# A gated cross-attention with a routed expert layer: the attention stage rewritten as 32 written-out steps of one batch

## The diff under test

The attention stage is written anew on all engines. What it does:

- `blocks`, with its hardware loop, is gone. Every engine's program has its steps written out, one batch per step, with constant addresses and wait values, and the additions to a semaphore that set instructions apart are left out in this stage.
- The scores by query and their maxima run two batches ahead of the exponentials instead of one. The maxima are transposed as f32 and split into two bf16 parts after that, not before.
- The transposed heads get a bank of their own (`HB`); before they shared `PVB` with the weighted values. `HB` also takes the router's scores and the positions, which were in `SB[1]`. For this one bank (`PR`) takes all projections, after each other; before there were two.
- The bias of the values and that of the output become one row, `bop = bv @ Wo + bo`, which a product with a row of ones adds in `project_out`. VectorE's addition in `values` becomes a copy on ScalarE, and GpSimd's `add_bias` goes.
- `keep_warm` multiplies a tile of ones with itself, 128 x 512 in bf16; nothing reads the result. It runs 24 times at the start, 12 times before the first step, and twice per step from batch 1 on, into `HB`.
- At the start the constants come in two pieces, some of them on ScalarE's queue, and ScalarE's queue also stacks the first chunk's keys.

The diff, cut to its core:

```diff
-        def blocks(eng, body):
-            body(0)
-            with eng.Fori(1, B // 8 - 1) as j:
-                body(j)
-            body(B // 8 - 1)
...
-        SB, STB, PVB, SMALL, PA, PB = bank[0:2], bank[2:4], bank[4], bank[5], bank[6], bank[7]
-        heads_ps = PVB[:, :].rearrange("p (h d) -> p h d", h=NH)
-        mT_ps = SMALL[0:2 * NH, 256:320].bitcast(BF16)
+        SB, STB, PVB, SMALL, HB, PR = bank[0:2], bank[2:4], bank[4], bank[5], bank[6], bank[7]
+        PB = PR
+        heads_ps = HB[:, :].rearrange("p (h d) -> p h d", h=NH)
+        mT_ps = SMALL[0:NH, 256:384]
...
         @block.scalar
+            def values(n, ps):
+                act.wait_ge(pe_v, n + 1)
+                if n >= 2:
+                    act.wait_ge(pe_pv, 16 * (n - 1))
+                nc.scalar.activation(v9[:, n % 2, :, :, 0:DK], ps[:, :].rearrange("p (k h d) -> p k h d", k=CH, h=NH),
+                                     ACT.Copy).then_inc(a_v, 1)
...
         @block.vector
+            def maximum_high(b):
+                dve.wait_ge(pe_mT, b + 1)
+                if b >= 2:
+                    dve.wait_ge(m_in[b % 2], 32 * (b // 2))
+                nc.vector.tensor_copy(mTs[:, b % 2, 0, :], mT_ps).then_inc(d_mh, 1)
+
+            def maximum_low(b):
+                dve.wait_ge(d_mh, b + 1)
+                nc.vector.tensor_tensor(mTs[:, b % 2, 1, :], mT_ps, mTs[:, b % 2, 0, :], ALU.subtract).then_inc(d_mT, 1)
...
         @block.tensor
+            def keep_warm(ps, n):
+                for _ in range(n):
+                    mm(ps[:, :], warm[:, 0:128], warm[:, :], start=True, stop=True)
...
-                mm(SMALL[:, D:2 * D], onT[:, :], wo_sb[:, :], start=True, stop=True).then_inc(pe_o, 1)
+                mm(SMALL[:, D:2 * D], ones[0:1, :], bop[:, :], start=True, stop=False)
+                mm(SMALL[:, D:2 * D], onT[:, :], wo_sb[:, :], start=False, stop=True).then_inc(pe_o, 1)
...
+            for b in range(B + CH + 1):
+                c, u = b // CH, b % CH
+                if real(b):
+                    scores_by_key(b, 0)
+                    scores_by_key(b, 1)
+                if real(b + 2):
+                    scores(b + 2, 0)
+                if real(b + 1):
+                    transpose_maximum(b + 1)
+                if real(b - 1):
+                    heads_by_query(b - 1)
+                if real(b + 2):
+                    scores(b + 2, 1)
+                if real(b):
+                    weighted_values(b, 0)
+                    scores_by_key(b, 2)
+                if u == 0 and there(c + 1):
+                    project_v(c + 1, PR)
+                if u == 1 and there(c + 2):
+                    transposes_x(c + 2, PR)
+                if u == 2 and there(c + 2):
+                    project_q(c + 2, PR)
+                if u == 3 and there(c + 2):
+                    project_k(c + 2, PR)
+                if real(b):
+                    weighted_values(b, 1)
+                    scores_by_key(b, 3)
+                if real(b + 2):
+                    scores(b + 2, 2)
+                if real(b - 1):
+                    transpose_attended(b - 1)
+                if real(b + 2):
+                    scores(b + 2, 3)
+                if real(b):
+                    weighted_values(b, 2)
+                    if b:
+                        keep_warm(HB, 2)
+                if real(b - 1):
+                    project_out(b - 1)
+                if u == 0 and there(c - 2):
+                    positions(c - 2, b)
+                if u == 1 and there(c + 2):
+                    transposes_ctx(c + 2, PR)
+                if u == 2 and there(c - 1):
+                    transpose_rows(c - 1)
+                if u == 3 and there(c - 1):
+                    router(c - 1, b)
+                if real(b):
+                    weighted_values(b, 3)
```

More of the change, by code:

```diff
@@ L261, in stack_third, with load_x @@
[L261 to L282, removed]
+            def load_x(n):
+                sp.dma_start(x_sb[:, CH * n:CH * (n + 1), :], x[CH * n:CH * (n + 1), :, :].rearrange("b s d -> s b d"))\
+                    .then_inc(x_in[n % 4], 16)
@@ new lines, in stack_free, with stack_q_high, stack_q_low, stack_k_high @@
+            def stack_free(n):
+                if n >= 2:
+                    sp.wait_ge(pe_st, 16 * (n - 1))
+            def stack_q_high(n):
+                sp.wait_ge(a_hq, n + 1)
+                stack(n, 0, (0, 1, 2))
+            def stack_q_low(n):
+                sp.wait_ge(a_mq, n + 1)
+                stack(n, 0, (3, 4))
+                sp.wait_ge(p_lq, n + 1)
+                stack(n, 0, (5,))
+            def stack_k_high(n):
+                sp.wait_ge(a_hk, n + 1)
+                stack(n, 1, (0, 3, 5))
@@ new lines, in stack_k_low, with maxima @@
+            def stack_k_low(n):
+                sp.wait_ge(a_mk, n + 1)
+                stack(n, 1, (1, 4))
+                sp.wait_ge(p_lk, n + 1)
+                stack(n, 1, (2,))
+            def maxima(b):
+                sp.wait_ge(d_mT, b + 1)
+                t0 = (b % CH) * S
+                for part in range(NMAX):
+                    row = ROWS + part
+                    sp.dma_start(qs[row:128:64, b // CH % 2, :, t0:t0 + S], mTs[:, b % 2, part, :])\
+                        .then_inc(m_in[b % 2], 16)
@@ L315, in ffn_weights @@
                                  wdn[128 * n:128 * n + rows_n, :].rearrange("p (e w) -> p e w", e=E)).then_inc(wf_in, 16)
[L317 to L336, removed]
+            for b in range(B):
+                c, u = b // CH, b % CH
+                if u == 0 and there(c + 1):
+                    stack_free(c + 1)
+                    stack_q_high(c + 1)
+                if u == 2 and there(c + 4):
+                    load_x(c + 4)
+                    load_ctx(c + 4)
+                if real(b + 1):
+                    maxima(b + 1)
+                if u == 0 and there(c + 1):
+                    stack_q_low(c + 1)
+                    stack_k_high(c + 1)
+                if u == 1 and there(c + 1):
+                    stack_k_low(c + 1)
+                if 8 <= b < 8 + E:
+                    ffn_weights(b - 8)
             sp.wait_ge(d_nt, 1)
@@ L452, in _ @@
             pool.wait_ge(zeroed, 4)
-            rotate_k(0, 0)
-            power(0, 1)
+            pool.wait_ge(c_in, 16 * NW0)
+            rotate_k(0)
+            power(1)
+            low(0, 0)
+            low(0, 1)
+            rotate_k(1)
+            power(2)
             nc.gpsimd.memset(qs[:, 1, :, :].bitcast(U32), 0).then_inc(zeroed, 1)
             nc.gpsimd.memset(ks[:, 1, :, :].bitcast(U32), 0x3F803F80).then_inc(zeroed, 1)
-            low(0, 0, 0)
-            low(0, 0, 1)
-            rotate_k(0, 1)
@@ L493, in _ @@
-            blocks(pool, body)
-            J = B // 8 - 1
-            power2(J, 1)
-            scatter(J, 0, range(CH))
-            scatter(J, 1, range(CH))
+            low(1, 0)
+            for b in range(B):
+                c, u = b // CH, b % CH
+                if u == 0:
+                    if there(c + 1):
+                        low(c + 1, 1)
+                    if there(c - 3):
+                        scatter(c - 3, (2, 3))
+                if u == 1 and there(c - 1):
+                    power2(c - 1)
+                if u == 2:
+                    if there(c + 2):
+                        rotate_k(c + 2)
+                    if there(c - 2):
+                        scatter(c - 2, (0,))
+                if u == 3:
+                    if there(c + 2):
+                        low(c + 2, 0)
+                    if there(c + 3):
+                        power(c + 3)
+                    if there(c - 2):
+                        scatter(c - 2, (1,))
@@ L499, in send @@
+            scatter(NCH - 3, (2, 3))
+            power2(NCH - 1)
+            scatter(NCH - 2, range(CH))
+            scatter(NCH - 1, range(CH))
             def send(q):
@@ new lines, in high, with middle @@
+            def high(n, t, ps):
+                if n:
+                    act.wait_ge(stack_in[(n - 1) % 2], STACKED * ((n - 1) // 2 + 1))
+                act.wait_ge((pe_q, pe_k)[t], n + 1)
+                nc.scalar.activation(parts[:, t, 0, :], ps[:, :], ACT.Identity, bias=bqk_sb[:, t:t + 1])\
+                    .then_inc((a_hq, a_hk)[t], 1)
+            def middle(n, t):
+                act.wait_ge((d_rq, d_rk)[t], n + 1)
+                nc.scalar.activation(parts[:, t, 1, :], r1[:, t, :], ACT.Copy).then_inc((a_mq, a_mk)[t], 1)
@@ L571, in attended, with rows @@
                 act.wait_ge(pe_aT, b + 1)
-                if counts(b):
+                if b:
                     act.wait_ge(pe_o, b)
                 nc.scalar.activation(onT[:, :], SMALL[:, 0:D], ACT.Copy).then_inc(a_aT, 1)
-            def rows(j, cc):
-                c = 2 * j + cc
+            def rows(c, batches):
                 act.wait_ge(d_sc2, c + 1)
-                act.wait_ge(scattered[cc], 16 + 128 * j)
```

(200 more changed lines are left out.)

839 lines of the change are left out of this document (261 added, 578 removed).

## What the kernel has to compute

```python
def attn(q, k, v):                                  # q = layernorm(x), k = v = ctx
    q, k = rope(q), rope(k)
    Q, K, V = heads(q @ Wq.T + bq), heads(k @ Wk.T + bk), heads(v @ Wv.T + bv)
    p = softmax(einsum('bhqd,bhkd->bhqk', Q, K) / sqrt(8))
    return merge(einsum('bhqk,bhkd->bhqd', p, V)) @ Wo.T + bo
x = x + tanh(g_xattn) * attn(layernorm(x), ctx, ctx)
def ffn(h):
    xn = rms_norm(h, norm_scale)
    scores = xn @ w_router.T                        # 8 experts
    ids = top_k(scores, 2); c = softmax(scores)[ids]
    val, gate = split(xn @ w_up[e].T)               # 2 x 352
    return sum over ids of c * ((val * silu(gate)) @ w_down[e].T) + h
x = x + tanh(g_ffn) * ffn(layernorm(x))
```

## Where the time went without the edit

| | |
|---|---|
| time, median of 3 runs | 592.36 us (588.79 to 595.04) |
| the profiled execution's own time | 588.87 us |
| its span | 586.8 us |
| TensorE busy | 441.8 us (75%) |
| VectorE busy | 314.6 us (54%) |
| ScalarE busy | 258.8 us (44%) |
| GpSimd busy | 211.1 us (36%) |
| mean granted TensorE clock | 0.784 of full speed |
| instructions | 13,510 |

### Its profile

The page is one execution under the profiler, slowest core; times in us unless marked ns, Lnnn a source line. Parts: engine busy times, 40 slices in busy tenths (PEclk is TensorE's granted clock), DMA queues, the critical chain, the costliest instruction groups (busy, mean ns, idle before and its releaser), DMA issues.

```text
span 586.8 us, 13510 instructions
## 1 busy us (share of the span) xinstructions
PE 441.8 (75%) x3718; PEld 294.6 (50%) x3719; DVE 314.6 (54%) x1157; ACT 258.8 (44%) x570; POOL 211.1 (36%) x205
## 2 busy tenths in 40 slices
PE   1567888868857788778879684249999999999910
PEld 1234555445434454454445352127877877777810
DVE  3456587646646645646646343315555555555525
ACT  2324466444444444544443252115555555555500
POOL 2822223442442532522430602623434434433420
PEclk9869698956968956956855555559999999999975
DMA  4425245710411311310310100222222221211039
GB/s 137 106 72 133 74 123 152 181 52 5 130 52 40 100 46 36 100 46 1 96 52 2 39 3 10 69 69 63 59 56 57 54 56 52 57 54 52 26 127 303
DMA packets 53308, 43.19 MB, mean 74 GB/s; under 512 B 7647, under 2 KB 49889, under 8 KB 53265
## 3 DMA queue, kind: packets, MB, share of 16 engines
q1 hardware_dynamic: 48272, 33.77, 21.2%
q0 software_dynamic: 4416, 8.63, 4.6%
q10 hardware_dynamic: 576, 0.27, 0.2%
HBM read 18.58 MB, written 11.75 MB: 52 GB/s over the span
## 4 chain that ended last, share of the span: by engine, by line
PE 57%; issue 18%; DVE 7%; DMA 5%; POOL 5%; ACT 3%; SPq 1%; another core or an unknown queue 1%; DVEq 0%; POOLq 0%; ACTq 0%
PE bank L1432 9%; PE bank L1410 8%; PE bank L1412 7%; PE bank L1242 4%; PE bank L1422 4%; PE bank L1197 4%; POOL slots_dram L435 4%; PE bank L1229 3%; PE bank L1198 3%; PE bank L1251 3%; PE bank L1216 2%; PE bank L1270 2%; DMA yl<-result_dram 2%; PE bank L1402 1%
## 5 line engine op out<-in xcount | busy, mean ns | idle before, releaser
L559 ACT ACTIVATE pt<-bank 128x512 f32<-128x512 f32 x128 | 75.6, 596 | 76.5 <-PE bank L1229 67.6
L504 POOL DMA_INDIRECT result_dram<-ys,yi x72 | 70.4, 978 | 107.8 <-ACT ys L686 103.6
L778 DVE TENSOR_REDUCE nmx<-bank 128x4 f32<-128x512 f32 x128 | 85.1, 679 | 29.5 <-remote 12.3
L435 POOL DMA_INDIRECT slots_dram<-xr,slu x64 | 62.2, 972 | 20.3 <-issue 17.7
L1242 PE MATMUL bank<-pt,v 128*9 128x128 f32 x1024 | 59.8, 330 | 10.4 <-issue 6.8
L1432 PEld LDWEIGHTS bank<-wf_sb,hT 128*128 128x128 f32 (+1 forms) x432 | 56.9, 190 | 21.1 <-issue 16.9
L1128 DVE TENSOR_TENSOR hh<-sg,bank 128x352 f32<-128x352 f32 x72 | 37.5, 521 | 55.9 <-PE bank L1412 45.5
L1432 PE MATMUL bank<-wf_sb,hT 128*128 (+1 forms) x432 | 60.8, 277 | 2.0 <-DVE hT L1138 1.8
L1216 PE MATMUL bank<-ks,qs 62*128 62x128 bf16 x512 | 49.3, 258 | 14.9 <-DVE tp L908 5.5
L1410 PE MATMUL bank<-wf_sb,xT 128*128 x144 | 56.1, 472 | 0.0
L1412 PE MATMUL bank<-wf_sb,xT 128*128 x144 | 55.0, 464 | 0.0
(11 more groups left out here) (149 smaller groups left out, 759.5 us busy)
## 6 DMA issues: line engine op xcount, KB each, us to landing
qs<-parts SPq DMA_DIRECT2D x48, 128.0 KB
ks<-parts SPq DMA_DIRECT2D x48, 128.0 KB
xs<-slots_dram SPq DMA_DIRECT2D x72, 66.0 KB
yl<-result_dram SPq DMA_DIRECT2D x8, 512.0 KB, 5.8
wf_sb<-in_wup SPq DMA_DIRECT2D x8, 352.0 KB, 3.5
x_sb<-in_x SPq DMA_DIRECT2D x8, 256.0 KB, 3.0
ctx_sb<-in_ctx_in SPq DMA_DIRECT2D x8, 256.0 KB, 3.8
out<-x_sb SPq DMA_DIRECT2D x8, 256.0 KB, 4.5
```

The source lines that it names most:

```text
L435: nc.gpsimd.indirect_dma_start(out=slots_dram, out_offset=bass.IndirectOffsetOnAxis(ap=slu[:, cc, k, kk:kk + 1], axis=0), in_=xr[:, cc, k, ...
L504: nc.gpsimd.indirect_dma_start(out=result_dram, out_offset=bass.IndirectOffsetOnAxis(ap=yi[:, r:r + 1], axis=0), in_=ys[:, r, :], in_offse ...
L559: nc.scalar.activation(pt[:, 4 * g:4 * g + 4, :], STB[g % 2][:, :].rearrange("p (h s) -> p h s", h=4), ACT.Exp, scale=SCORE_SCALE).then_in ...
L778: nc.vector.tensor_reduce(nmx[:, at:at + 4], SB[g % 2][:, :].rearrange("p (h s) -> p h s", h=4), AX.X, ALU.max, negate=True).then_inc(d_ma ...
```

## Measured

Faster: a run takes 2.4% less time than it did.

The changed kernel takes 576.28 us (median of 10 runs, 567.5 to 582.05) against 593.0 us for the kernel before beside it (10 runs, 582.3 to 596.79). The ratio is 0.9756, with a 95% interval from 0.9653 to 0.986: faster by 1.4 to 3.5%, where 9% was forecast. The ratio is taken from the faster runs of each kernel alone, so it is not the quotient of the medians (0.972).

The account below looks back on a forecast made before the run. The prediction took TensorE's program order to set the attention stage's pace, with occasional waits. From 592.4 us it took 42.5 for the loop and 25 for waits, last chunks and start, and added 12 for constant pairs: 537 us, range 510 to 562.

Parts of the forecast that it names:

- the step with the largest gain in the sum: Attention stage: writing out the hardware loop brings its four chunks from 43.4 to 32.8 us each, saving 42.5 us.
- 25 us estimated for fewer waits, the last chunks and the start: Attention stage: earlier maxima, own bank for transposed heads, bias inside projection, values on ScalarE; with the start, 25 us saved.
- The pairs of constant products, 12 to 20 us, with 12 in the sum: Attention steps on TensorE: 31 pairs, 0.40 us each at high clock, 0.65 at low, add 12 to 20 us.
- The strongest way to the other side: Attention stage: clock stays 0.50, stacking waits add 2 us, chunks take 40.6 us; about 600 us; slower by over 1%: 0.07.

## Afterwards

### Why the prediction was right about the direction and wrong about the size

The direction was right: with 2.4% the kernel is faster. The size was not: 537 us were forecast, with a range from 510 to 562 us, and 576.3 us were measured. The right direction was in part luck, since the step with the largest gain in the sum failed. The new order also turned the scatters of a chunk from two groups of four into two, two and four, which the prediction did not consider; with all eight in one row the changed kernel took 588.4 us (ratio 0.9926, interval 0.9871 to 0.9981), so little of its gain was left. How much of the 2.4% comes from that new order was not separated.

**The main cause of the measured outcome.** The middle chunks of the attention stage, those during which rows of earlier chunks are scattered into slots, are paced by these scatters of GpSimd wherever four or more of them run back to back, and the change left four of each chunk's eight standing so. During a group of four, results of TensorE reached VectorE and ScalarE late, and these mostly stood still for 2.4 to 4.1 us; TensorE ran partly idle, and its granted clock fell to 0.50 within the group or just behind it. The slower work is the larger part of the price. With the scatters spread two to a step, three middle chunks took 107.9 us instead of 121.4: TensorE's idle time was the same (10.5 against 10.6 us), while its busy time for the same products fell from 110.8 to 97.4 us, at a clock of 0.91 to 1.00 instead of 0.79 to 0.83. That the interrupted work is what lowers the clock is read from their order in time and was not tested by itself. The number of scatters is the same in all these kernels; only how they stand differs. In the changed kernel (two, two and four over three steps) a middle chunk takes 40 to 41 us and the kernel 576.3 us. With the scatters spread two to a step it took 34 to 38 us and 557.4 us, with all eight in one row 44 us and 588.4 us. The same spread in the kernel before, with its loop written out, brought it from 584.1 to 568.2 us, though there only the first middle chunk reached the pace of the chunk ahead of it; in the later ones the pairs ran together again.

**The step that failed: "If the four looped chunks run like the first two, that takes away 4 x 10.6 = 42.5 us".** The chunks inside the hardware loop were slower by 10.6 us than the two ahead of it, and the prediction put this down to the loop and its register work. But the first scatter stood in the first chunk of the loop too, at 112.43 us. With the loop written out alone the chunks kept 43.8 to 44.0 us, and with the scatters spread as well the first of them, with five scatters in it instead of eight, fell to 30.9. In the changed kernel, which has no loop there, three middle chunks took 40.1 to 40.7 us where this step had 32.8. The trace before held the hint: in three of the four looped chunks VectorE waited 3.3 to 4.1 us at a time with no instruction named as the releaser (an unnamed wait), each time during or just behind a group of scatters. Writing the loop out was worth 1.5% by itself (584.1 us, ratio 0.9855, interval 0.9774 to 0.9936); this interval overlaps that of the whole change (0.9653 to 0.986).

The Trainium skill, "Runtime: NRT & Kernel Launch", section "Instruction fetch mechanics", says that a taken branch breaks the sequential prefetch of instructions when its target is not in the window held, and names this as one reason why kernels prefer full unrolling. The pace of a chunk shows no gain of that kind here: it was 43.9 us on average without the loop and 43.4 us with it.

**25 us estimated for fewer waits, the last chunks and the start: much too high.** At the start the first scores by key came at 44.5 us instead of 40.1, since twelve constant products (4.4 us) and the scores of a second batch stand ahead of them. At the end of the stage, two rows of eight scatters put waits of 5.67 us and of 2.50 and 5.46 us into the chain that ended last. The stage as a whole ended 12.0 us earlier (349.84 against 361.81 us), for all causes together.

**The pairs of constant products, 12 to 20 us, with 12 in the sum: priced too low as work, and only as work.** A pair was put at 0.40 us at the high clock and 0.65 us at the low one; it took 0.53 and 0.97 us from start to start, and all pairs 21.8 us of TensorE's time. But without them the clock of the middle chunks fell from 0.79 - 0.83 to 0.65 - 0.71, and the kernel took 574.3 us, with an interval of the ratio (0.9527 to 0.9729) that overlaps that of the changed kernel. So their net cost is not told apart from zero. The prediction did not have what the pairs give back.

The Trainium skill, "TensorE: Matmul & The Clock Gate", section "What's actually happening", says that the throttled state is the default and that activity releases it. This agrees with those clocks, and with the product that took 0.41 us ahead of an idle stretch of 3.15 us and 0.61 us after it.

**A term that was left out: the product that adds the bias row.** It has one row on the contracted side but costs as much as the full product behind it, 0.41 us at the high clock and 0.72 at the low one. Without it the kernel took 558.8 us (ratio 0.9395, interval 0.9314 to 0.9476), 17.5 us less than the changed kernel. In the one profile taken the gain lay outside the middle chunks, though, three of which took 125.0 us instead of 121.4, so there less work for TensorE did not shorten the time.

**The strongest way to the other side** was that the clock stays at 0.50 and that stacking transfers hold up each chunk for 2 us, so about 600 us. It did not come about: the mean granted clock was 0.837, and from 44 to 127 us the waits for stacked keys came to 4.6 us.

**What stays open.** Why a row of scatters delays TensorE's results was not tested. The traces show late results, and in a row of eight and two of three groups of four TensorE's own starts 0.7 us apart, but not what the two engines contend for. The load of the transfer engines does not order it: their busy share was 0.27 during a group of four in the kernel before (118.70 to 123.50 us), behind which VectorE had waited 4.11 us, and 0.41 while two pairs ran in the spread kernel (208 to 216 us) without an unnamed wait of more than 0.8 us. No kernel without scatters was run. Two stretches at the start of the stage also took 59.9 to 67.7 us in three kernels whose programs are alike up to there, so single profiles do not settle differences of some 8 us there.

### What to carry to other kernels

Before a slow stretch is put down to the loop around it, look for what else begins with it: here the first scatter fell into the first turn of the loop. Spread indirect transfers from GpSimd in time: of the same 64 scatters, those of the middle chunks in groups of two instead of four or eight were worth 16 to 31 us. Price a small product from the timeline and not from its rows: here a bias added by a product of one row cost what the full product behind it did, at every step.

### What the runs showed of the hardware that was not expected

- Two scatters of 128 rows in a row left the other engines nearly alone, with unnamed waits of at most 1.9 us in the middle chunks of the kernel with spread scatters. In groups of four VectorE and ScalarE mostly waited 2.4 to 4.1 us, in rows of eight often 5.5 us and more (7.00 and 7.31 us in one), and they mostly went on one to two microseconds after the last one.
- In a row of eight, and in two of three groups of four, TensorE started one or a few records each 0.7 us, where it otherwise starts eight of the same records within 0.4 us.
- Constant products that nothing reads, two per step, took 21.8 us of TensorE's time and left the total unchanged within the measurement, while the granted clock of the middle chunks was some 0.12 higher with them than without.
- With the scatters spread, TensorE stood idle as long as before in three middle chunks (10.5 against 10.6 us), but spread over them and not gathered about groups of scatters, and the granted clock was 0.91 to 1.00 instead of 0.79 to 0.83.
